# One load for each routed tile with all of its ends; VectorE keeps the two columns

## The diff under test

Each tile is loaded whole, all 288 columns, by one transfer, and the separate loads of the ends with their semaphores go. VectorE reads the column's number from a register and copies the two columns of each tile to the place where they were loaded before, just before it makes the low part of that pair's rows. A place of the ring is loaded again once that low part is made (before: once the rows were transposed). Six pairs instead of eight have own places. The table of places is laid out by kind instead of by tile, and SyncE's register loads are shorter. Eleven waits of a pair on other engines' work for an earlier pair are dropped or replaced.

```diff
@@ -10,7 +10,7 @@
 ALU = mybir.AluOpType
 ACT = mybir.ActivationFunctionType
 AX = mybir.AxisListType
-PE_ENGINE, SP_ENGINE = mybir.EngineType.PE, mybir.EngineType.SP
+PE_ENGINE, SP_ENGINE, DVE_ENGINE = mybir.EngineType.PE, mybir.EngineType.SP, mybir.EngineType.DVE
 P = 128
 D = 256
@@ -86,7 +86,7 @@
-OWN = 8
+OWN = 6
 RINGED = NPAIR - OWN
@@ -96,6 +96,11 @@
 OWN_BEHIND = {5 + 3 * m: RINGED + m for m in range(OWN)}
+
+
+def kept(n):
+
+    return sum(len(tiles_of(m)) for m in range(n + 1))
 TAIL = 3
@@ -268,10 +273,11 @@
         hrow = at("hrow", HR, [P, TILES, ROW])
         hrow_i = hrow[:].bitcast(I32)
         empty = at("empty", HR + (TILES - 1) * ROW, [P, ROW])
-        xs = at("xs", HR, [P, RING, 2, D])
-        xs_own = [at(f"xs_own{n}", where, [P, 2, D]) for n, where in enumerate(
-            (C + 2560, C + 6144, C + 6656, HR + 4096, *range(Bq + 15360, Bq + 17408, 2 * D)))]
-        y_sb = at("y_sb", HR + RING * 2 * D, [P, RING, 2, D])
+        xs = at("xs", HR, [P, RING, 2, ROW])
+        xs_own = [at(f"xs_own{n}", where, [P, ROW]) for n, where in enumerate(
+            (C + 2560, C + 6144, C + 6144 + ROW, C + 6144 + 2 * ROW,
+             *range(Bq + 15360, Bq + 15360 + 7 * ROW, ROW)))]
+        y_sb = at("y_sb", HR + RING * 2 * ROW, [P, RING, 2, D])
         y_in = [at(f"y_in{k}", where, [P, TILES, D]) for k, where in enumerate(
             (A + 6144, A + 6144 + TILES * D, Bq + 3072, Bq + 3072 + TILES * D))]
@@ -436,8 +442,7 @@
         s_xs = [sem(f"xs_loaded{n}") for n in range(RING)]
-        s_ends = [sem(f"ends_loaded{n}") for n in range(RING)]
-        s_own = sem("own_places_loaded")
+        s_own, s_kept = sem("own_places_loaded"), sem("ends_kept")
         s_back = [sem(f"y_sent{n}") for n in range(RING)]
         s_rxT, s_rxhi, s_rxlo, s_rgu, s_rsilu, s_rg, s_rgT, s_rghi, s_rglo, s_rdown, s_ry = (sem("r_" + n) for n in (
             "xT", "xhi", "xlo", "gate_up", "silu", "g", "gT", "ghi", "glo", "down", "y"))
@@ -459,8 +464,16 @@
         def rows_of(n):
-            m = n - RINGED
-            return xs[:, n % RING] if m < 0 else xs_own[m]
+            if n < RINGED:
+                return [xs[:, n % RING, i, :] for i in tiles_of(n)]
+            return [xs_own[2 * (n - RINGED) + i][:] for i in tiles_of(n)]
+
+        def rows_loaded(eng, n):
+
+            if n < RINGED:
+                eng.wait_ge(s_xs[n % RING], 16 * loads_of(n))
+            else:
+                eng.wait_ge(s_own, 16 * own_loads())
         def whole(b):
@@ -538,46 +551,29 @@
             sp.wait_ge(s_marks, 1)
             counts = [[sp.value_load(marks[0:1, k, r:r + 1], min_val=32, max_val=16 * loads_of(NPAIR - RING + r))
                        for r in range(RING)] for k in range(TOPK)]
-            own_place = [nc.alloc_register(SP_ENGINE, f"own_place{n}") for n in range(4)]
-
-            def row_and_column(n, of):
-
-                return ([sp.snap(of[2 * i], min_val=0, max_val=XG_ROWS - P) for i in tiles_of(n)],
-                        [sp.snap(of[2 * i + 1], min_val=D, max_val=ROW - 2) for i in tiles_of(n)])
-
-            def load_rows(n, row, loaded):
+            own_place = [nc.alloc_register(SP_ENGINE, f"own_place{n}") for n in range(2)]
+
+            def load_rows(n, of, loaded):
                 for i in tiles_of(n):
-                    sp.dma_start(rows_of(n)[:, i, :], xg[bass.ds(row[i], P), 0:D]).then_inc(loaded, 16)
-
-            def load_ends(n, row, col, loaded):
-
-                for i in tiles_of(n):
-                    with nc.allow_non_contiguous_dma(reason="a row's destination and weight"):
-                        sp.dma_start(ends[:, n, i, :], xg[bass.ds(row[i], P), bass.ds(col[i], 2)]
-                                     ).then_inc(loaded, 16)
+                    row = sp.snap(of[i], min_val=0, max_val=XG_ROWS - P)
+                    sp.dma_start(rows_of(n)[i], xg[bass.ds(row, P), :]).then_inc(loaded, 16)
             for n in range(RINGED):
-                if n % 4 == 0:
-                    sp.load(place, places[0:1, 4 * n:4 * n + 16])
-                row, col = row_and_column(n, place[4 * (n % 4):4 * (n % 4) + 4])
+                if n % 8 == 0:
+                    sp.load(place, places[0:1, 2 * n:2 * n + 16])
                 if n == 0:
                     sp.wait_ge(s_sent, 16 * TILES * TOPK)
                 if n >= RING:
-                    sp.wait_ge(s_rxT, n - RING + 1)
-                load_rows(n, row, s_xs[n % RING])
-                if n >= RING:
-                    sp.wait_ge(s_ends[n % RING], 16 * loads_of(n - RING))
-                load_ends(n, row, col, s_ends[n % RING])
+                    sp.wait_ge(s_rxlo, n - RING + 1)
+                load_rows(n, place[2 * (n % 8):2 * (n % 8) + 2], s_xs[n % RING])
                 if n in OWN_BEHIND:
                     m = OWN_BEHIND[n]
-                    sp.load(own_place, places[0:1, 4 * m:4 * m + 4])
-                    row, col = row_and_column(m, own_place)
+                    sp.load(own_place, places[0:1, 2 * m:2 * m + 2])
                     if m == RINGED:
                         sp.wait_ge(s_y, UNITS_FIRST)
                         sp.wait_ge(s_shared, UNITS_FIRST // SH)
-                    load_rows(m, row, s_own)
-                    load_ends(m, row, col, s_own)
+                    load_rows(m, own_place, s_own)
             for k in range(TOPK):
@@ -963,24 +959,18 @@
             def x_hi(n):
                 act.wait_ge(s_rxT, n + 1)
-                if n >= 2:
-                    act.wait_ge(s_rgu, n - 2 + 1)
                 nc.scalar.activation(xT_hi[:, n % 2].rearrange("p i c t -> p (i c t)"), ps[:, 6 + n % 2, :], ACT.Copy
                                      ).then_inc(s_rxhi, 1)
             def g_rows_hi(n):
                 act.wait_ge(s_rgT, n + 1)
-                if n >= 2:
-                    act.wait_ge(s_rdown, n - 2 + 1)
                 nc.scalar.activation(gT_hi[:, n % 2].rearrange("p i t -> p (i t)"), ps[:, 2 + n % 2, 0:2 * P],
                                      ACT.Copy).then_inc(s_rghi, 1)
             def silu_rows(n):
                 act.wait_ge(s_rgu, n + 1)
-                if n >= 2:
-                    act.wait_ge(s_rg, products(n - 2))
                 nc.scalar.activation(r_silu[:, n % 2], ps[:, n % 2, :].rearrange("p (i w) -> p i w", i=2)[:, :, 0:H],
                                      ACT.Silu).then_inc(s_rsilu, 1)
@@ -1310,10 +1300,8 @@
                     return ps[first:end, Y0, n * NTL:(n + 1) * NTL]
                 dve.wait_ge(s_places_mm, 1)
-                by_tile = places[0:1, 0:2 * NTL].rearrange("p (n two) -> p n two", two=2)
-                nc.vector.tensor_copy(by_tile[:, :, 0], column(0, 0, 1)).then_inc(s_places, 1)
-                nc.vector.tensor_copy(by_tile[:, :, 1], column(1, 0, 1)).then_inc(s_places, 1)
-                nc.vector.tensor_copy(places[0:1, 2 * NTL:3 * NTL], column(2, 0, 1)).then_inc(s_places, 1)
+                for m in range(3):
+                    nc.vector.tensor_copy(places[0:1, m * NTL:(m + 1) * NTL], column(m, 0, 1)).then_inc(s_places, 1)
                 link(nc.vector.tensor_scalar(aside[:, 0, :], column(3), lane[:], None, ALU.is_gt))
                 link(nc.vector.tensor_scalar(aside[:, 1, :], column(4), lane[:], None, ALU.is_le))
                 settle()
@@ -1600,8 +1588,25 @@
                 for e in splits.get(n, []):
                     split_routed(e)
+            COLUMNS = 16
+            column_at = [nc.alloc_register(DVE_ENGINE, f"column{n}") for n in range(COLUMNS)]
+
+            def keep_ends(n):
+
+                if n == 0:
+                    dve.wait_ge(s_places, 3)
+                if 2 * n % COLUMNS == 0:
+                    dve.load(column_at, places[0:1, NTL + 2 * n:NTL + 2 * n + COLUMNS])
+                rows_loaded(dve, n)
+                for i in tiles_of(n):
+                    col = dve.snap(column_at[(2 * n + i) % COLUMNS], min_val=D, max_val=ROW - 2)
+                    nc.vector.tensor_scalar(ends[:, n, i, :].bitcast(I32),
+                                            rows_of(n)[i][:, bass.ds(col, 2)].bitcast(I32),
+                                            0, None, ALU.bitwise_or).then_inc(s_kept, 1)
+
             def x_lo_rows(n):
+                keep_ends(n)
                 dve.wait_ge(s_rxhi, n + 1)
                 nc.vector.tensor_tensor(xT_lo[:, n % 2].rearrange("p i c t -> p (i c t)"), ps[:, 6 + n % 2, :],
                                         xT_hi[:, n % 2].rearrange("p i c t -> p (i c t)").bitcast(F32), ALU.subtract
@@ -1617,12 +1622,7 @@
             def g_rows(n):
                 dve.wait_ge(s_rsilu, n + 1)
-                if n < RINGED:
-                    dve.wait_ge(s_ends[n % RING], 16 * loads_of(n))
-                else:
-                    dve.wait_ge(s_own, 32 * own_loads())
-                if n >= 2:
-                    dve.wait_ge(s_rgT, n - 2 + 1)
+                dve.wait_ge(s_kept, kept(n))
```

(19 more changed lines are left out.)

## The program it belongs to

```python
probs = jax.nn.softmax(xt @ w_router, axis=-1)
top_w, top_i = jax.lax.top_k(probs, 4)
top_w = top_w / jnp.sum(top_w, axis=-1, keepdims=True)
cw = jnp.zeros((T, E), xt.dtype).at[jnp.arange(T)[:, None], top_i].add(top_w)
g = jax.nn.silu(jnp.einsum('td,edh->teh', xt, we1)) * jnp.einsum('td,edh->teh', xt, we3)
g = g * cw[:, :, None]
moe_out = jnp.einsum('teh,ehd->td', g, we2)
shared = jax.nn.silu(xt @ ws1) * (xt @ ws3) @ ws2
out = shared / 5 + moe_out * 4 / 5
```

## The kernel as it stood

| | before |
|---|---|
| median of three runs | 369.61 us (369.5 to 369.77) |
| profiled execution's own time, its span | 370.25 us, 368.5 us |
| TensorE busy | 336.9 us (91%) |
| VectorE busy | 252.9 us (69%) |
| ScalarE busy | 196.6 us (53%) |
| GpSimd busy | 201.4 us (55%) |
| mean granted TensorE clock | 0.991 of full speed |
| chain that ended last | PE 42%, SyncE's queue 24%, DVE 14%, issue 11%, DMA 4%, ACT 3%, POOL 2% |
| DMA packets | 54,730, of which 17,600 under 512 B |

### One profiled run, no edit

One profiled execution on the slowest core, in us unless ns is written; L12 is line 12 of the kernel. 1 busy time (PEld: TensorE's weight loads), 2 busy tenths in 40 slices (PEclk: granted clock), 3 DMA queues, 4 the chain that ended last, 5 costly groups with the idle time before them and its releaser, 6 DMA issues.

```text
span 368.5 us, 8253 instructions
## 1 busy us (share of the span) xinstructions
PE 336.9 (91%) x2370; PEld 311.7 (85%) x2370; DVE 252.9 (69%) x711; ACT 196.6 (53%) x436; POOL 201.4 (55%) x278
## 2 busy tenths in 40 slices
PE   7997999998999999999999798798797989999895
PEld 6787899998899998988788597798787989998684
DVE  2989898789978857658986564255443555566786
ACT  2566877656766477464433255365463666665100
POOL 1586754332788767377873025455653656677600
PEclk9999999999999999999999999899998999999999
DMA  7326700000222298732222455666665655898735
GB/s 226 118 68 228 253 16 18 27 15 4 80 98 83 89 332 283 253 127 107 109 96 85 96 128 160 162 180 173 177 164 157 186 164 158 299 332 287 271 142 169
DMA packets 54730, 56.36 MB, mean 153 GB/s; under 512 B 17600, under 2 KB 47040, under 8 KB 54688
## 3 DMA queue, kind: packets, MB, share of 16 engines
q1 hardware_dynamic: 46736, 34.21, 32.5%
q0 software_dynamic: 6864, 19.80, 14.0%
q10 hardware_dynamic: 1088, 1.84, 1.5%
HBM read 31.43 MB, written 24.40 MB: 151 GB/s over the span
## 4 chain that ended last, share of the span: by engine, by line
PE 42%; SPq 24%; DVE 14%; issue 11%; DMA 4%; ACT 3%; POOL 2%; DVEq 0%; POOLq 0%; ACTq 0%
PE ps L1675 10%; SPq L557 9%; PE ps L1677 9%; PE ps L1676 9%; SPq L551 8%; PE ps L1838 4%; SPq L539 2%; SPq L562 2%; DMA y_rows<-y_sb,aside 2%; PE ps L1849 2%; DVE w_lo_routed L1335 2%; PE ps L2022 1%; PE ps L1872 1%; DMA cols<-in_L_c_dram 1%; PE ps L1775 1%
## 5 line engine op out<-in xcount | busy, mean ns | idle before, releaser
L723 POOL DMA_INDIRECT y_rows<-y_sb,aside x79 | 77.6, 982 | 72.4 <-ACT y_sb L993 59.3
L688 POOL DMA_INDIRECT xg_rows<-hrow,slot_u x64 | 66.9, 1046 | 20.8 <-issue 17.8
L1675 PE MATMUL ps<-rpool 128*128 128x256 f32 (+3 forms) x228 | 68.7, 301 | 4.9 <-DVE rpool L1128 4.9
L1677 PE MATMUL ps<-rpool 128*128 128x256 f32 (+3 forms) x228 | 65.7, 288 | 0.0
L1676 PE MATMUL ps<-rpool 128*128 128x256 f32 (+3 forms) x228 | 65.6, 288 | 0.0
L1675 PEld LDWEIGHTS ps<-rpool 128*128 128x128 f32 x228 | 43.4, 190 | 7.1 <-DVE rpool L1128 6.5
L1675 PE MATMUL ps<-w_hi_routed,xT_hi 128*128 x158 | 46.2, 293 | 1.9 <-DVE xT_lo L1606 1.7
L1676 PE MATMUL ps<-w_lo_routed,xT_hi 128*128 x158 | 45.7, 289 | 0.0
L1677 PE MATMUL ps<-w_hi_routed,xT_lo 128*128 x158 | 45.7, 289 | 0.0
L1676 PEld LDWEIGHTS ps<-rpool 128*128 128x128 f32 x228 | 43.5, 191 | 0.5
L1677 PEld LDWEIGHTS ps<-rpool 128*128 128x128 f32 x228 | 43.4, 190 | 0.6
(11 more groups left out here) (220 smaller groups left out, 909.2 us busy)
## 6 DMA issues: line engine op xcount, KB each, us to landing
xs<-xg_rows SPq DMA_DIRECT2D x64, 128.0 KB
y_in<-y_rows SPq DMA_DIRECT2D x16, 512.0 KB, 5.8
xg_rows<-empty SPq DMA_DIRECT2D x4, 576.0 KB, 3.4
x_in<-in_L_attn_x_dram SPq DMA_DIRECT2D x16, 128.0 KB, 2.1
w_raw_routed<-in_L_ffn_we_dram SPq DMA_DIRECT2D x8, 256.0 KB, 3.9
out_dram<-x SPq DMA_DIRECT2D x16, 128.0 KB, 1.8
xs_own<-xg_rows SPq DMA_DIRECT2D x15, 128.0 KB
wmod_sb<-in_L_wmod_dram ACTq DMA_DIRECT2D x3, 512.0 KB, 5.6
```

The costliest lines, as they stand in the source:

```text
L688: nc.gpsimd.indirect_dma_start(out=xg, out_offset=bass.IndirectOffsetOnAxis(ap=slot_u[:, t, k:k + 1].bitcast(U32), axis=0), in_=hrow[:, t, ...
L723: nc.gpsimd.indirect_dma_start(out=yb, out_offset=bass.IndirectOffsetOnAxis(ap=dest[:, 2 * n + i:2 * n + i + 1].bitcast(U32), axis=0), in_ ...
L1675: nc.tensor.matmul(dst, w[0], x_[0], start=first, stop=False)
L1677: return nc.tensor.matmul(dst, w[1], x_[0], start=False, stop=last)
```

## On the chip

Faster: a run takes 5.2% less time than it did.

The changed kernel takes 350.65 us (median of ten runs, 349.67 to 353.12) against 369.69 us (ten runs of the kernel before): a ratio of 0.9479, 95% interval 0.9445 to 0.9513, 19.0 us less. The profiled execution took 349.83 us, its span is 348.1 us.

A forecast was written before the change was run, and what follows sets the result against it. The prediction took SyncE's load-issuing queue to bound the routed pairs, with TensorE setting the pace after the change: 369.6 - 18.4 + 1.5 = 352.7, so 353 us, range 349.5 to 359.

The forecast's parts named there:

- The queue's work falls below TensorE's: Routed pairs: SyncE's three ring pairs plus one own fall from about 11 to 5.5 us, below TensorE's 8.5; saves 18.4 us.
- register work, short waits and the lower clock of some stalled stretches: Pairs 4 to 28: said to make up the excess beyond TensorE's recorded 12.4 us wait for row loads; not sized separately.
- The own places: Loop over pairs: a pair with an own place adds as much SyncE work again; no separate saving was forecast.
- The charge of 1.5 us: Added for start and slips, as VectorE's work per pair grows from about 1.9 to some 2.4 us, under 2.82.
- The later release of a ring place: Ring loads: the longer wait before a place is loaded again is covered by four places; no time charged.
- The case in which each read from a register's place holds VectorE for 0.98 us: All 40 pairs: VectorE would need 3.8 us each and set the pace, about 385 us; slower by over 0.2%: 0.03.
- The dropped waits: Waits removed in the pairs: they had long been met, so dropping them gives nothing.
- What follows the pairs: After the last ten pairs, which already run at TensorE's pace: moves up as it is, with no saving of its own.

## Looking back

### Why the prediction was right

The main cause is shown: SyncE's queue, which issues the loads, set the pace of the pairs, and the change takes half of its issues and two own pairs out of its way. From pair 4 to pair 28 TensorE needed 68.11 us instead of 86.06, and of the 12.4 us for which it had waited for row loads nothing is left. The range of 349.5 to 359 us held the measured 350.65; the forecast of 353 was 2.35 us too high.

The queue's work falls below TensorE's. The forecast was that pairs 4 to 28 would take 67.7 us, 18.4 less; measured were 68.11, 17.95 less. From its first issue for the pairs to its last the queue took 107.6 us before and never waited for a place of the ring; after the change it took 88.8 us, of which 36.0 were such waits. So its own work fell to 52.8 us, about half, as the forecast had it (from about 11 to about 5.5 us for three ring pairs and one own pair). With 79 more issues of 128 rows added to the changed kernel, whose data nobody reads, the time rose to 360.06 us, which gives back half of the 19.0 us; with one-row issues, each 0.25 us instead of 0.33, it rose to 356.53. When every tile was loaded in two halves of 64 rows, each 0.47 us or more, the kernel took 375.42 us although no ends were loaded. In the changed kernel and these three variants the pairs took longer the longer the issues held the queue (30.5, 48.1, 61.8 and 79.6 us of issues for 96.28, 100.70, 107.27 and 119.94 us of pairs). The first 17.6 us more of issues cost only 4.4 us, since they mostly used up the queue's 36.0 us of waiting, of which 4.8 were left. The Trainium skill, page "Perfetto Trace Analysis", section "What 'DMA-bound' means", lists the issuing engine's sequencer as one of the limits and says that a track solid with DMA slices is descriptor generation, not data movement; the trace agrees that issuing was the limit and not the data: SyncE's queue had 24% of the chain before and DMA transfers 4%. But the queue was not solid with issues: they were 61.5 of its 107.6 us, and the rest was register loads and other work between them.

The 17.95 us are more than the 12.4 us of recorded waits. The forecast put the difference down to register work, short waits and the lower clock of some stalled stretches. TensorE's busy time fell by 5.7 us (336.9 to 331.2) with the same 2,370 matmuls, and two stretches with a mean granted clock of 0.86 are gone; these parts were not separated.

The own places were not priced by themselves in the forecast; they are part of the 18.4 us. With that part alone, six own places instead of eight in the kernel before, the time fell by 4.7 us, from 369.23 to 364.55 (3.8 us, 2.0 to 5.7, by the ratio of the runs). So of the 18.0 us between pairs 4 and 38, in one trace of each kernel, the two own places have 5.7 (114.24 to 108.52) and the 79 issues of 128 rows 11.0 (107.27 to 96.28); the 1.2 us between 108.52 and 107.27 belong to what else the kernel before has, such as four more loads of sixteen registers on SyncE and its waits, and these were not separated. By the medians the same three steps are 4.7, 9.4 and 4.5 us. The traces are those of the fastest execution with six own places (362.90 us) and of the slowest with the 128-row issues added (361.34), so how much the third step is worth stays open.

The small packets as load on the DMA engines cost nothing that shows. With 10,880 packets of 8 bytes added to the changed kernel in 17 transfers, the pairs took 96.27 us against 96.28, at a DMA share of 0.86 against 0.80 between 228 and 240 us, and the time was 351.45 us, its ratio (0.9498 to 0.958) overlapping that of the changed kernel (0.9445 to 0.9513). The Trainium skill, page "DMA: Bandwidth & Descriptors", section "Why small descriptors are slow", gives every packet a fixed cost in the DMA engine; the busier DMA engines of this run are in line with that, but here they had time left, and it did not reach the pairs.

The charge of 1.5 us for VectorE's new work, for the start and slips, is the term that was mis-sized. The two kept columns took 0.23 us in an ordinary pair, against 0.5 forecast with register work, and the register loads 0.8 us each, 4.1 us in all five, against 1 us each. They fell into the time for which VectorE waits for ScalarE, 1.06 us in an ordinary pair and 37.0 us in all, and TensorE did not stop for them. Pair 4 came 0.37 us earlier than before, not later, and pairs 4 to 28 took 0.41 us more than the 67.7 forecast, so nothing is left to charge. Without the charge the sum gives 351.2 us, 0.55 us above the measured 350.65. The later release of a ring place was forecast to be covered by the four places, and it was: TensorE waited for no row load. The case in which each read from a register's place holds VectorE for 0.98 us did not come: the operation with that read took 0.16 us.

The dropped waits were forecast to give nothing. With seven of the eleven put back the pairs took 0.35 us longer in one trace, and the time was 352.21 us, ratio 0.9549 (0.9502 to 0.9595) against 0.9479 (0.9445 to 0.9513). Of the 2.7 us between the two traces 1.1 lie ahead of the first pair, where none of these waits acts; whether the waits are worth more than the 0.35 us stays open.

What follows the pairs was forecast to move up as it is. In the profiled executions the time from pair 38 to the end fell from 38.68 to 36.61 us. The 2.07 us cannot be put down to the change: the part is the same in all variants, and their profiled executions took from 36.62 us (tiles loaded in halves) to 37.95 us (the kernel before with six own places) for it, the changed kernel with one-row issues 37.92 and with 128-row issues 36.68. It is one execution of each. With these 2.07 us the two spans differ by 20.4 us, where the medians differ by 19.0.

### What to carry to other kernels

When an engine's wait ends with a load, ask next what the load waited for: if the queue that issues it works through without a semaphore wait, its issues and the register work between them are the limit, and their number and length are what to price first, ahead of bytes and packets. Here a transfer of 8 bytes from each of 128 rows held the queue for 0.33 us, as long as one of the whole rows; let such numbers ride with the rows and have an engine with idle time pick the numbers out. Splitting each transfer in two made this queue slower than it was before the change, 375.42 us against 369.23. And once the queue is ahead, fewer issues bring nothing more: after the change it stood waiting for 36.0 us.

### What the runs showed of the hardware that was not expected

The time for which a transfer with an address from a register held SyncE's queue did not go in step with its rows: 0.25 us for one row, 0.33 us for 128 rows, whether of 8, 1,024 or 1,152 bytes, and 0.47 us for 64 rows of 1,152 bytes. Most issues of 128 rows that follow each other start 0.52 us apart, those of 64 rows 0.66. A transfer of 640 pieces of 8 bytes with a fixed address held it for 0.43 us. In between stand single issues of up to 2.3 us: ten of 158 over 0.5 us in the kernel before, three of 79 in the changed one, eight of 79 in the variant with seven waits put back, whose transfers are the same, and one of 158 when half of the issues moved one row. What makes them, and what makes an issue of half the rows longer, these runs do not show.

TensorE's granted clock was 0.86 on average in two of the stalled stretches before (228 to 240 and 276 to 288 us), that is partly 1.2 and partly 2.4 GHz; after the change it was 1.00 in all stretches of the pairs. The mean over an execution was 0.985 to 0.994 in the fourteen executions of the kernel before that were run beside the experiments, 0.995 to 1.0 in the twelve of the changed one and 0.977 to 0.980 in the four with tiles loaded in halves, where TensorE waited most for rows.
